# Attention and FFN block on one core: first stack copies on two queues, two scratch halves, keys ahead of the second queries, and two norms applied by GpSimd

**Profile.** How to read it: one execution, slowest core, us unless ns; L and a number is a source line. 1 busy time by engine, 2 the same in 40 slices (tenths; PEclk the granted TensorE clock), 3 DMA queues, 4 the chain that set the end, 5 groups by cost and what they waited for, 6 DMA issues and landing times. The chain is left out here.

```text
span 451.9 us, 9274 instructions
## 1 busy us (share of the span) xinstructions
PE 385.2 (85%) x2924; PEld 226.9 (50%) x2924; DVE 350.0 (77%) x1362; ACT 287.8 (64%) x598; POOL 198.9 (44%) x393
## 2 busy tenths in 40 slices
PE   3528798889899979997999998999999889998934
PEld 2415544445555645564555554565556444653524
DVE  3449788788989889888789898989988798863233
ACT  1313675677677757866587776876787658677512
POOL 3032345443555544465345455555546533544220
PEclk9958999999999999999899999999999999999886
DMA  4493355435534463354432653355335521200000
GB/s 148 84 220 111 123 179 178 131 104 175 176 121 136 152 201 108 129 193 152 132 126 91 207 163 121 129 171 171 112 134 180 182 99 56 84 10 26 0 23 25
DMA packets 47355, 57.21 MB, mean 127 GB/s; under 512 B 4251, under 2 KB 41163, under 8 KB 47307
## 3 DMA queue, kind: packets, MB, share of 16 engines
q1 hardware_dynamic: 46203, 55.44, 37.7%
q10 hardware_dynamic: 1104, 1.18, 1.6%
HBM read 28.91 MB, written 25.69 MB: 121 GB/s over the span
## 5 line engine op out<-in xcount | busy, mean ns | idle before, releaser
L708 DVE CUSTOM_DVE_ANT_0 sq<-sq,causal 128x256 f32<-128x256 f32 (+3 forms) x512 | 242.8, 512 | 47.8 <-PE sq L399 38.0
L547 ACT ACTIVATE probs<-st 128x384 f32<-128x384 f32 (+1 forms) x384 | 197.3, 530 | 97.7 <-PE st L367 94.7
L399 PE MATMUL sq<-k_stack,q_stack 96*128 96x256 bf16 (+3 forms) x512 | 135.1, 307 | 28.7 <-DVE max_row L708 11.2
L367 PE MATMUL st<-q_stack,k_stack 99*128 99x128 bf16 (+3 forms) x512 | 133.3, 302 | 8.7 <-ACT probs L547 4.9
L883 POOL TENSOR_SCALAR_AFFINE_SELECT probs<-probs 128x512 f32<-128x512 f32 x128 | 80.2, 643 | 57.4 <-ACT probs L547 57.0
L399 PEld LDWEIGHTS sq<-k_stack,q_stack 96*128 96x128 bf16 x512 | 47.6, 99 | 98.7 <-DVE max_row L708 38.3
L423 PE MATMUL po<-probs,v_ones 128*32 128x512 f32 (+3 forms) x1024 | 89.5, 444 | 0.0
L708 DVE DVE_READ_ACCUMULATOR2_ANT max_row<- 128x1 f32 x512 | 72.4, 141 | 0.0
L367 PEld LDWEIGHTS st<-q_stack,k_stack 99*128 99x128 bf16 x512 | 47.7, 98 | 38.2 <-ACT probs L547 23.6
L895 POOL TENSOR_TENSOR parts<-rest,parts 128x512 bf16<-128x512 f32 x30 | 34.8, 1161 | 52.9 <-ACT parts L604 52.9
L457 PE MATMUL spare<-hT,w_qk 128*128 128x256 f32 x116 | 36.7, 400 | 1.0 <-ACT hT L576 1.0
(11 more groups left out here) (84 smaller groups left out, 420.3 us busy)
## 6 DMA issues: line engine op xcount, KB each, us to landing
stacks_dram<-parts SPq DMA_DIRECT2D x30, 384.0 KB, 2.8
q_stack<-stacks_dram SPq DMA_DIRECT2D x30, 384.0 KB
k_stack<-stacks_dram SPq DMA_DIRECT2D x30, 384.0 KB
stacks_dram<-parts SPq DMA_DIRECT2D x30, 256.0 KB, 3.1
stacks_dram<-parts SPq DMA_DIRECT2D x30, 128.0 KB, 2.8
x_in<-in_x_dram SPq DMA_DIRECT2D x8, 256.0 KB, 9.0
x_res<-in_x_dram SPq DMA_DIRECT2D x8, 256.0 KB, 4.6
out_dram<-y SPq DMA_DIRECT2D x8, 256.0 KB, 7.9
```

The source lines that it names most:

```text
L367: last = nc.tensor.matmul(st_bank[n % ST][:, at:at + N - kb * P], lhsT=k_stack[0:SHIFTED, pg, h, kb * P:(kb + 1) * P], rhs=q_stack[0:SHIFT ...
L399: last = nc.tensor.matmul(sq_bank[n % SQ][:, at:end], lhsT=q_stack[0:STACK, g, h, qb * P:(qb + 1) * P], rhs=k_stack[0:STACK, g, h, 0:(qb + ...
L547: nc.scalar.activation(probs[:, gg % 2, h, lo:hi], st_bank[n % ST][:, 0:hi - lo], ACT.Exp, scale=SCALE).then_inc(st_read, 1)
L708: last = nc.vector.tensor_tensor_reduce(out=row, in0=row, in1=causal[:, N - (qb + 1) * P:N], scale=1.0, scalar=LOWEST, op0=ALU.add, op1=AL ...
```

**Old kernel.**

- three runs: 454.53, 456.08, 456.64 us
- the profiled execution, its own time: 453.6 us
- its span (first to last instruction): 451.9 us
- PE busy: 385.2 us, 85% of the span
- DVE busy: 350.0 us, 77%
- ACT busy: 287.8 us, 64%
- POOL busy: 198.9 us, 44%

**Computes.**

```python
h = _layernorm(x, axis=-1) * (1 + ca) + sa
x = x + ga * _L0_attn_ref(h, L0_attn_Wq, L0_attn_Wk, L0_attn_Wv, L0_attn_Wo)
h = _layernorm(x, axis=-1) * (1 + cb) + sb
x = x + gb * _L0_ffn_ref(h, L0_ffn_W_r, L0_ffn_W_k, L0_ffn_W_v, L0_ffn_mu_r, L0_ffn_mu_k)
```

**Patch.** Five edits.

1. At the start the copies of the keys' stacks (`first_stack`) are divided between SP and ACT: SP issues 17 DMAs (all parts of the queries, the middle part of the keys, and for group 1 their low part), ACT 7.
2. Also at the start: DVE makes `silu_c` before the first statistics; the statistics of batch 1 come before `rest_part` of K1; POOL fills `v_ones` first and takes `inverse_std` of batch 1 before the low part of K1; ACT takes the middle part of Q1 and both parts of K1 ahead of its last three copies.
3. The scratch gets a leading dimension of 2 (`b % 2`), and `save` waits for the loads of one batch earlier.
4. K0 and Q1 change places in the tables of PE, ACT, DVE and POOL (K0 at -31 and after, Q1 at -23 and after). On SP `save_K0` goes from -16 to -22, `save_Q0` to -29, `stack_0` from -11 to -12.
5. `norm_apply` goes from DVE to POOL for x from batch 2 on (slot -51, was -50 and -49) and for x1 up to the seventh batch (slot 105, was 105 and 106).

```diff
@@ tables
-    "HT": (-45,), "Q0": (-41, -39), "Q1": (-31, -29), "K0": (-23, -22), "K1": (-10, -9),
+    "HT": (-45,), "Q0": (-41, -39), "K0": (-31, -29), "Q1": (-23, -22), "K1": (-10, -9),
...
-    "std": -53, "Q0": -35, "Q1": -25, "K0": -18, "K1": -5, "wo": 58, "wv": 84, "std1": 103,
-    "square": 120, "y": 131,
+    "std": -53, "std1": 103, "norm": -51, "norm1": 105,
+    "Q0": -35, "K0": -25, "Q1": -18, "K1": -5, "wo": 58, "wv": 84, "square": 120, "y": 131,
...
-    "x": -92, "save_Q0": -28, "save_Q1": -16, "save_K0": -16, "stack_0": -11, "save_K1": -4, "stack_1": 0,
+    "x": -92, "save_Q0": -29, "save_K0": -22, "save_Q1": -16, "stack_0": -12, "save_K1": -4, "stack_1": 0,
@@ save
-                if b > 0:
-                    for g in (2 * half, 2 * half + 1):
-                        n = b - 1 if half == 0 else b
-                        if n:
-                            sp.wait_ge(stacked[g], 16 * 2 * n)
+                for g in (2 * half, 2 * half + 1):
+                    n = b - 2 if half == 0 else b - 1
+                    if n > 0:
+                        sp.wait_ge(stacked[g], 16 * 2 * n)
@@ SP, start
-            first_stack(sp, 0, 0, s_first_q)
-            first_stack(sp, 1, 0, s_first_q)
+            first_stack(sp, 0, 0, (0, 1, 2))
+            first_stack(sp, 0, 1, (1,))
+            first_stack(sp, 1, 0, (0, 1, 2))
+            first_stack(sp, 1, 1, (1, 2))
@@ ACT, start
-            first_stack(act, 0, 1, s_first_k)
+            first_stack(act, 0, 1, (0, 2))
+            mid_part("Q1", 0)
             hi_part("K1", 0)
-            first_stack(act, 1, 1, s_first_k)
-            mid_part("Q1", 0)
             mid_part("K1", 0)
+            first_stack(act, 1, 1, (0,))
@@ DVE, start
             rest_part("Q1", 0)
-            rest_part("K1", 0)
             dve.wait_ge(x_loaded, 32)
             norm_stats(x_in, 0, 0)
             norm_stats(x_in, 0, 2)
             norm_aggr(0, 1)
+            rest_part("K1", 0)
+            dve.wait_ge(ready["HT"], 1)
             norm_apply(x_in, x_norm, 0, norm_done, 1, range(TT))
@@ POOL
+            def norm_apply(src, dst, i, done, b):
+                pool.wait_ge(rstd_done[i], b + 1)
+                if b > 0:
+                    pool.wait_ge(ready["H2T" if i else "HT"], b)
+                for a in range(TT):
+                    last = nc.gpsimd.tensor_scalar(dst[:, a, :], src[:, a, :], mean_var[:, i, a, 0:1],
+                                                   rstd[:, i, a:a + 1], ALU.subtract, ALU.mult)
+                last.then_inc(done, 1)
...
             inverse_std(0, 0)
+            nc.gpsimd.memset(v_ones[:, :, :, HD:VW], 1.0).then_inc(s_ones, 1)
             low_part("Q1", 0)
+            inverse_std(0, 1)
             low_part("K1", 0)
-            nc.gpsimd.memset(v_ones[:, :, :, HD:VW], 1.0).then_inc(s_ones, 1)
-            inverse_std(0, 1)
```

More of the change, by code:

```diff
@@ L194, in build @@
         spare = [ctx.enter_context(nc.psum_tensor(f"spare{i}", [P, N], F32)) for i in range(2)]
-        scratch = nc.dram_tensor("stacks_dram", [2, 2, len(Q_PARTS), 2, HD, GH, N], BF16).ap()
+        scratch = nc.dram_tensor("stacks_dram", [2, 2, 2, len(Q_PARTS), 2, HD, GH, N], BF16).ap()
         st_ready = sem("st_ready")
@@ L260, in bank_of, with first_stack @@
             return START_BANK[u] if at_start(u, b) else spare[spare_no[u, b] % 2]
-        def first_stack(eng, g, i, seen):
+        def first_stack(eng, g, i, which_parts):
             u, stack, which = (("Q0", q_stack, Q_PARTS), ("K0", k_stack, K_PARTS))[i]
-            for part, done in enumerate((hi_done[u], mid_done[u], lo_done[u])):
-                eng.wait_ge(done, 1)
+            seen = (s_first_q, s_first_k)[i][g]
+            for part in which_parts:
+                eng.wait_ge((hi_done[u], mid_done[u], lo_done[u])[part], 1)
                 for s in range(len(which)):
@@ L269, in first_stack @@
                         eng.dma_start(stack[s * HD:(s + 1) * HD, g, :, :],
-                                      parts[g * HD * GH:(g + 1) * HD * GH, i, 0, part, :]).then_inc(seen[g], 16)
+                                      parts[g * HD * GH:(g + 1) * HD * GH, i, 0, part, :]).then_inc(seen, 16)
         block = ctx.enter_context(nc.Block())
@@ L294, in save @@
                         src = parts[:, i, half, part:part + 1, :].to_broadcast([P, hi - lo, N])
-                    sp.dma_start(scratch[i, half, lo:hi].rearrange("s g d h n -> (g d h) s n"), src
+                    sp.dma_start(scratch[b % 2, i, half, lo:hi].rearrange("s g d h n -> (g d h) s n"), src
                                  ).then_inc(saved[u], 16)
@@ L307, in stack_group @@
                     sp.dma_start(stack[0:STACK, g, :, :].rearrange("p h n -> p (h n)"),
-                                 scratch[i, half, :, g % 2].rearrange("s d h n -> s d (h n)")
+                                 scratch[b % 2, i, half, :, g % 2].rearrange("s d h n -> s d (h n)")
                                  ).then_inc(stacked[g], 16)
@@ L689, in norm_apply @@
             def norm_apply(src, dst, i, done, b, tiles):
[L690 to L693, removed]
+                dve.wait_ge(rstd_done[i], b + 1)
                 for a in tiles:
@@ L696, in norm_apply @@
                                                    rstd[:, i, a:a + 1], ALU.subtract, ALU.mult)
-                if tiles[-1] == TT - 1:
-                    last.then_inc(done, 1)
+                last.then_inc(done, 1)
             def max_tile(u):
@@ L797, in _ @@
             nc.vector.memset(h2T[:, 0:1], 0.0).then_inc(s_zero, 1)
+            dve.wait_ge(s_tanh, 1)
+            own(nc.vector.scalar_tensor_tensor(out=tanh_c[:, :], in0=tanh_c[:, :], scalar=1.0,
+                                               in1=condT[:, :], op0=ALU.add, op1=ALU.mult))
+            nc.vector.tensor_scalar(silu_c[:, :], tanh_c[:, :], 0.5, None, ALU.mult).then_inc(s_silu, 1)
             dve.wait_ge(x_loaded, 16)
@@ L801, in _ @@
             norm_aggr(0, 0)
[L802 to L805, removed]
             norm_apply(x_in, x_norm, 0, norm_done, 0, range(TT))
@@ L846, in _ @@
                         norm_aggr(1, b)
-                    elif what in ("norm1_a", "norm1_b"):
-                        norm_apply(x1, x1_norm, 1, x1_norm_done, b, range(0, 2) if what == "norm1_a" else range(2, TT))
+                    elif what == "norm1_a" and b == B - 1:
+                        norm_apply(x1, x1_norm, 1, x1_norm_done, b, range(TT))
                     elif what in ("mix_k", "mix_r"):
@@ L952, in _ @@
                         inverse_std(1, b)
+                    elif what == "norm" and b >= 2:
+                        norm_apply(x_in, x_norm, 0, norm_done, b)
+                    elif what == "norm1" and b < B - 1:
+                        norm_apply(x1, x1_norm, 1, x1_norm_done, b)
                     elif what in QK and b >= 1:
```

8 lines of the change are left out of this document (3 added, 5 removed), and 2 rows, old and new, of the table ACT_AT.

**Outcome.** The edit saved 4.2% of the run time.

The changed kernel took **435.87 us** (median of four runs, 435.22 to 439.12), the kernel before 455.62 beside it (four runs, 454.53 to 456.64). The ratio is 0.958, with a 95% interval of 0.954 to 0.963. The forecast was 443.2, range 435.5 to 450.0: the sign holds and the range holds by 0.4 us, but the gain is 19.75 us where 12.9 were worked out.

A forecast was written before the change was run, and what follows sets the result against it. The prediction took waits, seen on PE, the busiest engine, as the bound. Its terms, 6.5 + 3.9 + 1.2 + 1.3 = 12.9 us, took the profiled 453.6 to 440.7; with 2.5 for the median, 443.2, range 435.5 to 450.

The forecast's parts named there:

- start: Start of the kernel: first row maximum at 24.9 us instead of 31.4, gaining 6.5 us, bounds 5.5 and 7.2.
- stack loads: Turns between batches: PE's wait at group 0 goes, some stays at group 1; 3.9 of 9.9 us go, bounds 0.1 and 9.9.
- shift's transfer: Behind group 0's load on the same queue: 1.2 of PE's 1.8 us of waits go, bounds 0 and 1.8.
- maxima behind the start: PE's 5.8 us in 14 waits for row maxima: those behind a norm go, 1.3 us, bounds 0 and 3.
- GpSimd's norm: On POOL between mask and shift: 0.4 us an instruction, 1.6 a norm (1.3 to 2.3); ready before PE's shift, nothing lost.
- the steps that the prediction gave: At the start: ACT free at 19.7, its middle part done 20.3, POOL's low part 21.5, deviation 23.0, first row maximum 24.9.
- The rule of the Trainium skill that was weighed there: At the start, DVE's norm beside POOL's low part of K1: ends at 25.2 us if they block each other, 24.2 if not.
- the third rival: POOL holds up PE: norms over 2.9 us make PE wait; from 4.1 us the kernel is over 0.5% slower. Chance 0.04.
- the signs that the prediction itself named for being wrong: A norm on POOL over 2.9 us, PE waiting for normed tiles, or group 3's loads late behind K0's saves.
- the turn shown: Profiled turn between batches: group 0 forecast to start at 163.2, shift ready at 166.8, wanted by PE at 168.1.
- The factor of two: GpSimd's norm at twice VectorE's time: 0.69 us an instruction, 2.8 a norm; shift just in time, same sum, no margin.
- the second rival: At the turns both loads come in time: 9.9 + 1.8 + 2.5 + 7 = 21.2 us gained, so 434.9; chance 0.15.

The follow-up runs named there:

- the last run: The changed kernel with GpSimd's norm in a different form in each batch, some values replaced by constants or one operation left out; its time isn't used.

**Why the prediction was right and where it was wrong.**

**The sum.** By terms, from the two profiled executions:

| term | forecast, us | measured, us | from |
|---|---|---|---|
| start | 6.5 | 6.3 | first row maximum 31.38, now 25.06 |
| stack loads | 3.9 | 8.2 | 9.9 to 1.7 |
| shift's transfer | 1.2 | 0.7 | 1.8 to 1.1 |
| maxima behind the start | 1.3 | 2.1 | 11.2 - 5.4 to 4.6 - 0.85 (the wait at the start) |
| GpSimd's norm | 0 | -5.6 | 4.8 + 0.8 |
| half clock in batch 4 | not seen | 1.7 | estimate, last section |
| sum | 12.9 | 13.4 | span: 14.5; 1.1 are in none of these |

Of these 1.1 us, PE's waits for ACT's exponentials and copies of the values have 0.9 (4.9 to 4.5 and 2.2 to 1.7). Against them stands half clock in batch 0: from its fourth tile of scores on PE worked 5.6 us at half clock before (32.19 to 37.83) and 7.1 after (in 25.86 to 29.76 and 36.59 to 40.00), by the estimate of the last section 0.8 us more.

**The start** went by the steps that the prediction gave. The rule of the Trainium skill that was weighed there ("Advanced Engine Details and Errata", VectorE Performance Modes) says that VectorE's second port is shared with GpSimd and that the two block each other. The trace agrees: beside POOL's low part of K1 DVE's norm took 1.87 us instead of 1.12, one of its instructions 1100 ns at a median of 334; it began 0.13 us behind POOL's and ended 0.08 us behind it.

**GpSimd's norm is the step that failed.** The prediction took 0.4 us an instruction, 0.33 to 0.58, from a two-input product of the same size, and said that nothing is lost. It takes 0.79, outside the bounds. The norm's 3.14 us are past the 2.9 that the third rival named as the point from which PE waits, and PE waits: 4.8 us for the shift and 0.8 for normed tiles, two of the signs that the prediction itself named for being wrong. With 1.6 us of norm the shift would have been ready 0.9 us ahead of PE in the turn shown; it came 0.68 late. The rival had a chance of 0.04. Its own sum makes 13 x (3.14 - 2.9) = 3.1 us of this, its slower kernel only of norms from 4.1 us on. The 5.6 us came otherwise: the six norms of x, ahead of a shift that PE is waiting for, cost 5.2, as the cover in the turn shown was 3.14 - 0.68 = 2.5 us and not 2.9, and the seven of x1 at most 0.4. The form was wrong to compare with: the last run shows one operation with a value per partition at 600 ns where two inputs take 399. The Trainium skill ("GPSIMD Engine Reference", Engine selection) puts elementwise work with one input at about line rate on GpSimd, and with two at half. The measurement differs for this one-input form: 792 ns are 2.3 times VectorE's 345. The factor of two, weighed in the prediction, was the nearer one.

**The loads: right in mechanism, mis-sized.** Group 0's wait went and group 1 became late, as said: the issue at group 3's start, no wait at group 0, and at group 1 waits of 0.5 to 0.65 us, in three batches of seven where about 1 us in most was forecast. But 1.7 us stayed, not 6. With the norms on VectorE 4.0 and 4.6 us stay in the two traces of that kernel; the other 2 to 3 are covered by GpSimd's new wait, which lets PE come to group 1 later. Two misses thus cancel in part: without the first the second would have been smaller. The prediction costed the norm's wait and the load's wait apart, though both lie between group 0's start and group 1's.

**The rest of the gain.** Between the forecast and the median lie 7.3 us, of which 14.5 - 12.9 = 1.6 belong to the terms. The other 5.7 are the profiled executions: the one before was 2.5 us below the median that the forecast was made against, that of the change 3.25 above its own. In the three sets the runs of the kernel before that the ratios count took 447.6 to 458.0 us, at a mean granted clock of 0.949 to 0.968, those of the change, in the one set that it was in, 434.4 to 440.2 at 0.967 to 0.975. That fewer waits for loads also mean fewer stretches at half clock in the executions that weren't profiled fits this and is argued, not shown.

**Luck.** 435.87 us lie outside the 440 to 446 that the forecast gave as its own, and nearest to the second rival's 434.9, to which it gave 0.15. But that rival's way didn't come either: its terms were 9.9, 1.8, 2.5 and 7 us, and 8.2, 0.7, 2.1 and 6.3 came, less 5.6 us for GpSimd that it didn't have. That the traces' 14.5 us come near to the forecast's 12.9 is misses that cancel: the loads gave 4.3 us more, the half clock 1.7 that wasn't seen, and GpSimd took 5.6 that were put at nothing. The 5.7 us between executions, in no term, then carried the median to 0.4 us from the end of the range. The range's low end, 435.5, also stood above that rival's 434.9, although the prediction says that the range takes in nearly all of it.

**What to carry to other kernels.**

Price an instruction that moves to another engine from the same form there, operations and values per partition included; the row of the same shape but another form (456 ns, for 792) was off by a factor of 1.7. Two waits between the same two points of an engine's order are not added: one covers the other, and what removing one gives back may show only once the other is gone too. And look for what a queue puts behind a late item without needing it: here group 1's load behind K1's save.

**What the runs showed of the hardware.**

A wait of PE for a load cost more than its length when the clock fell behind it. In the kernel before, batch 4 began with a wait of 2.00 us and then 3.41 us at a granted clock of 0.50, 1.2 GHz instead of 2.4 (columns of the second view: window, its length, busy us of PE, PEld, DVE, ACT and POOL, granted clock, DMA share, GB/s):

```profile
213.99 0.39 PE L399 MATMUL sq<-k_stack,q_stack 96*128 96x512 bf16 x1 [2.00 <-DMA k_stack<-stacks_dram]
```

```profile
215.32:218.73 3.41, 3.41 (x15) 1.41 (x8) 0.76 (x2) 1.14 (x2) 0.66 (x2) 0.50 0.57 171
```

PE was busy for all of it, so at full clock the same work would have taken about half, an estimated 1.7 us less. In the run with the early norm three of the six waits for loads were followed by such stretches:

```profile
75.97:79.38 3.41, 3.41 (x13) 0.97 (x14) 0.87 (x3) 1.16 (x3) 1.15 (x1) 0.50 0.39 153
...
123.75:130.58 6.83, 6.37 (x23) 2.95 (x24) 2.27 (x6) 2.78 (x5) 3.91 (x9) 0.50 0.28 112
...
174.95:178.37 3.42, 3.42 (x13) 1.07 (x13) 0.80 (x3) 1.27 (x3) 2.63 (x8) 0.50 0.38 151
```

Together they are 13.7 us at half clock, PE busy for 13.2 of them, some 6.6 us of time by the same estimate; the other three waits, up to 1.88 us, were followed by none. In the profiled execution of the change, and in both runs of the last set that issue group 1's load first, no such stretch lies between 40 us and the last row maximum. Run again, the change had one (68.43 to 71.85 us), and so had its run with group 1's load first (69.25 to 72.66). No load was late there, but PE had just waited 1.0 us for GpSimd's shift (until 68.25 and 68.62), so it isn't only loads that bring one on. In the first execution of the change the same wait (0.99 us, until 69.34) was followed by none.
